# Limiting how many 256 KB weight pieces SyncE has in flight at the start of a cross-attention and feed-forward kernel

## The edit

Before piece m + 5 is issued, SyncE waits on the semaphore of piece m; the first five, and x in front of piece 2, go as before. The mask's issue waits for the last piece of unit 2, which is q 0, and so do all issues behind it, as SyncE takes them in order.

```diff
+DEPTH = 5
...
             sp.dma_start(cf[:], t["ctxT"]).then_inc(c_in, 16)
             for n in range(BY_CHUNKS):
                 for c in range(0, CHUNKS, GRAIN):
+                    if n * CHUNKS + c >= DEPTH:
+
+                        m = n * CHUNKS + c - DEPTH
+                        sp.wait_ge(chunk_in[m // CHUNKS][m % CHUNKS // GRAIN], 16)
                     if (n, c) == X_AT:
                         sp.dma_start(x[:], t["x"]).then_inc(x_in, 16)
                     sp.dma_start(raw[:, n, c:c + GRAIN], t["first"][n, c // GRAIN]).then_inc(chunk_in[n][c // GRAIN], 16)
+            sp.wait_ge(chunk_in[BY_CHUNKS - 2][-1], 16)
             sp.dma_start(mask_raw, t["mask"]).then_inc(mask_in, 16)
             for n in range(BY_CHUNKS, len(UNITS)):
                 unit(n)
```

## The program it belongs to

```python
def _L0_xattn_ref(query, key, value, position_ids, src_mask, Wq, Wk, Wv, Wo):   # B=16, S=64, E=512, H=32, KVH=8, D=128
    q = (query @ Wq).reshape(nb, q_len, H, D).transpose(0, 2, 1, 3)
    k = (key @ Wk).reshape(nb, q_len, KVH, D).transpose(0, 2, 1, 3)
    v = (value @ Wv).reshape(nb, q_len, KVH, D).transpose(0, 2, 1, 3)
    q = q * cos + _rotate_half(q) * sin
    k = k * cos + _rotate_half(k) * sin
    scores = jnp.einsum('bhqd,bhkd->bhqk', q, k) / jnp.sqrt(jnp.float32(D))
    scores = jnp.where(mask == 0, jnp.float32(-1000000000.0), scores)
    attn = jax.nn.softmax(scores, axis=-1)
    x = jnp.einsum('bhqk,bhkd->bhqd', attn, v)
    return x @ Wo

def _L0_ffn_ref(x, U1, V1, U2, V2, b1, b2):
    H = (x @ U1) @ V1 + b1
    gate, up = (H[..., :INTER], H[..., INTER:])
    return ((_silu(gate) * up) @ U2) @ V2 + b2

x = x + _L0_xattn_ref(_layernorm(x), ctx_4096, ctx_4096, pos, mask, Wq, Wk, Wv, Wo)
x = x + _L0_ffn_ref(_layernorm(x), U1, V1, U2, V2, b1, b2)
```

## Where the time went without the edit

| | before |
|---|---|
| time, median of 3 (range) | 109.81 us (109.75 to 110.88) |
| time of the profiled execution | 110.53 us |
| span of its slowest core | 108.7 us |
| TensorE busy | 98.8 us, 91% |
| VectorE busy | 75.1 us, 69% |
| ScalarE busy | 67.6 us, 62% |
| GpSimd busy | 28.4 us, 26% |
| read from HBM | 24.60 MB, 229 GB/s over the span |

### Its profile

One profiled execution on the slowest core, in us unless ns is written; L12 is line 12 of the kernel. 1 busy time (PEld: TensorE's weight loads), 2 busy tenths in 40 slices (PEclk: granted clock), 3 DMA queues, 4 the chain that ended last, 5 costly groups with the idle time before them and its releaser, 6 DMA issues.

```text
span 108.7 us, 1582 instructions; the slowest of 8 cores (106.9 to 108.7 us)
## 1 busy us (share of the span) xinstructions
PE 98.8 (91%) x520; PEld 73.0 (67%) x520; DVE 75.1 (69%) x127; ACT 67.6 (62%) x153; POOL 28.4 (26%) x28
## 2 busy tenths in 40 slices
PE   6956698896988999999999999999999999999980
PEld 6922243562837776768877768779686879899950
DVE  0037208731996998999999999966985885746521
ACT  5024143325884778999996969878969261566510
POOL 3031000492079802505441406060310200040000
PEclk9999999999999999999999999999999999999999
DMA  3596999999999999999997986405999850000002
GB/s 19 193 320 182 330 384 332 294 328 335 332 353 332 356 323 335 323 344 307 350 344 184 295 338 181 205 6 109 276 244 296 337 188 9 0 6 3 0 0 96
DMA packets 6615, 24.96 MB, mean 230 GB/s; under 512 B 1104, under 2 KB 1584, under 8 KB 4432
## 3 DMA queue, kind: packets, MB, share of 16 engines
q1 hardware_dynamic: 6416, 24.74, 71.2%
q0 software_dynamic: 48, 0.13, 0.4%
q10 hardware_dynamic: 144, 0.00, 0.1%
HBM read 24.60 MB, written 0.26 MB: 229 GB/s over the span
## 4 chain that ended last, share of the span: by engine, by line
PE 66%; DMA 12%; SPq 10%; DVE 4%; POOL 2%; issue 2%; ACT 1%; DVEq 0%
PE YB L594 22%; PE QB L594 17%; DMA raw<-wk_d 12%; SPq L219 9%; PE SB L635 6%; PE OB L658 5%; PE TQ L621 3%; PE OB L767 2%; POOL rot L254 2%; PE QB L774 2%; PE TP L645 2%; DVE wl L421 2%; PE OB L684 1%; DVE t L421 1%; PE SB L750 1%
## 5 line engine op out<-in xcount | busy, mean ns | idle before, releaser
L421 DVE TENSOR_TENSOR wl<-raw,wh 128x1024 fp32r<-128x1024 f32 (+1 forms) x33 | 38.3, 1196 | 4.5 <-ACT wh L290 4.5
L290 ACT ACTIVATE wh<-raw 128x1024 fp32r<-128x1024 f32 (+1 forms) x33 | 32.0, 1002 | 7.1 <-DMA raw<-first_d 2.2
L254 POOL TENSOR_TENSOR rot<-t 128x512 f32<-128x512 f32 x10 | 15.0, 1504 | 24.1 <-DVE t L421 24.1
L264 POOL TENSOR_TENSOR probs<-probs,rinv 128x256 f32<-128x256 f32 x8 | 8.9, 1108 | 27.4 <-DVE rinv L516 27.4
L594 PE MATMUL YB<-wh,oh 128*128 128x512 f32 x28 | 12.1, 431 | 0.0
L360 ACT ACTIVATE probs<-sm,rmax 128x64 f32<-128x64 f32 x32 | 10.7, 340 | 1.3 <-DVE rmax L511 1.2
L421 DVE TENSOR_TENSOR t<-QB,rope 128x512 f32<-128x512 f32 x16 | 10.2, 682 | 1.6 <-PE QB L594 1.5
L594 PE MATMUL YB<-wh,ol 128*128 128x512 f32 x28 | 11.1, 396 | 0.0
L594 PE MATMUL QB<-wh,xh 128*128 128x512 f32 x24 | 11.1, 462 | 0.0
L594 PE MATMUL YB<-wl,oh 128*128 128x512 f32 x28 | 11.1, 395 | 0.0
L635 PEld LDWEIGHTS SB<-kT,qT 128*128 128x128 f32 x64 | 8.2, 191 | 2.1 <-ACT qT L290 1.5
(11 more groups left out here) (116 smaller groups left out, 166.8 us busy)
## 6 DMA issues: line engine op xcount, KB each, us to landing
raw<-wo_d SPq DMA_DIRECT2D x8, 1024.0 KB, 7.9
raw<-wq_d SPq DMA_DIRECT2D x6, 1024.0 KB, 14.4
raw<-first_d SPq DMA_DIRECT2D x16, 256.0 KB, 9.2
v<-v_d SPq DMA_DIRECT2D x1, 1376.0 KB, 13.7
raw<-wk_d SPq DMA_DIRECT2D x1, 1024.0 KB, 12.7
raw<-wv_d SPq DMA_DIRECT2D x1, 1024.0 KB, 17.5
u<-u_d SPq DMA_DIRECT2D x1, 640.0 KB, 12.2
cf<-ctxT_d SPq DMA_DIRECT2D x1, 256.0 KB, 4.8
```

What stands on the lines that cost most here:

```text
L254: nc.gpsimd.tensor_tensor(rot[:, r % 2], t1[:, r % 2], t2[:, r % 2], ALU.add).then_inc(rot_ok, 1)
L264: nc.gpsimd.tensor_tensor(columns(g), columns(g), per_row(rinv, g), ALU.mult).then_inc(sm_ok, 1)
L290: return nc.scalar.activation(dst, src, ACT.Copy)
L421: return nc.vector.tensor_tensor(o, a, b, op)
```

## Measured

Change in run time: +2.8%.

The changed kernel took 113.75 us (median of 10 runs, 112.74 to 122.58), the kernel before 110.51 us (median of 10, 109.70 to 111.40). The ratio is 1.028 with a 95% interval of 1.0227 to 1.0334, about 3.1 us slower.

A forecast was written before the change was run, and what follows sets the result against it. The prediction took the first quarter to be bound by arrivals and the rest by TensorE. It added 0.4 us for the paced loads to 109.8 us, giving 110.2 us, range 108.7 to 111.4.

The forecast's parts named there:

- What bounds the start: First quarter: arrivals bind, through the piece issues to wk's 12.75 us transfer landing at 25.65; a shift reaches the end nearly whole.
- The turn of five pieces: Piece loads, five in flight: latency must stay under 4.8 us; at 4.9 to 5.1 us, two turns cost 0.2 to 0.6 us.
- the dip: Loads between 8 and 11 us: rate falls to 172, 216, 188 and 137 GB/s, against 311 around it.
- The wait in front of the mask and wk: wk issued near 18 instead of 12.90 us, behind four pieces whose 3.9 us of transfer hides its start; no cost added.
- The rest of my sum: Whole kernel: 109.8 us plus 0.4 us gives 110.2 us, with no further term.
- The way to a faster end: Loads at 8 to 11 us: if the deep queue makes the dip, 1.3 us less, 108.5 us; faster by over 1%: 0.24.

## Afterwards

### Why the prediction was wrong

I forecast 110.2 us, 0.4 us slower, in a range of 108.7 to 111.4. The kernel took 113.75, 3.1 us slower by the ratio.

**The main cause.** With only four or five of the 256 KB pieces outstanding when SyncE went on, the loads lost rate. Over 12 to 24 us the eight cores moved 266 GB/s each in the mean, for 333 before, 0.80 MB or 2.4 us of transfer less. The weights stream at full rate from there to 60 us, so the gap stays: the second value unit, v 1, lands 2.5 us later in the mean (32.9 for 30.4) and the mean span of the cores grows by 2.6 us (107.7 to 110.3). With more left outstanding the loss is gone: one wait in front of the mask, in the kernel before, cost 1.7% with four pieces outstanding and nothing (ratio 0.998, 0.992 to 1.003) with seven. Eight pieces in flight did not help while the mask's wait on the twelfth piece stayed (1.023), and moved 333 GB/s again without it.

How the rate is lost is known in part. The DMA engines were busy for 3% less of these 12 us, with 20% fewer bytes, so for the most part they did not stand idle: their packets took longer. With the one wait that left four pieces, 8 KB packets that started between 20 and 23 us took 0.49 us in the mean, with the one that left seven 0.37, in the kernel before 0.40. Why they took longer stays open, and two of the eight cores had the wait without the slow packets.

**What bounds the start: right, but wk was not the whole of it.** I said that the start is bound by arrivals and that a shift of the landing of the second key unit, wk, reaches the end nearly whole. On the mean core wk landed 2.0 us later (26.5 for 24.5), v 1 2.5, and the span grew by 2.6. With one wait in front of the mask on the twelfth piece, wk landed as before, at 24.5, and the kernel still took 1.7% longer, with v 1 0.7 us later: the units behind wk count too.

**The turn of five pieces: mechanism right, size wrong.** I saw that five in flight starve the transfers if a piece takes longer than five pieces' time, put that time at 4.8 us and a turn at 4.9 to 5.1 us, and so two turns at 0.2 to 0.6 us. Both figures were off. The 4.8 us came from a landing every 0.97 us, which is 270 GB/s and has the slow start and the dip in it; at the 333 GB/s that the kernel before moves from 12 us on, five pieces take 3.9 us. And a turn was longer: on the slowest core two turns took 5.85 and 5.57 us, the differences of the landings 6.69, 12.54 and 18.11. So the bound was not just touched but missed by far. The time of the first load was the wrong measure for a piece with four others in front of it. The twelfth piece landed about 1.1 us later in the mean of the cores: the mask goes as soon as it is there, at 16.9 us when only the mask waits and at 17.9 in the changed kernel. Five pieces in flight without the mask's wait gave a ratio of 1.0175 (1.009 to 1.026), 1.9 us, for my 0.4.

**The wait in front of the mask and wk, put at nothing: wrong.** I counted the four pieces in front of wk as 3.9 us of transfer that would hide its start, so that this wait cost nothing. Alone, in the kernel before, it gave a ratio of 1.017 (1.010 to 1.024). When the mask was issued, only 0.63 MB of the four pieces' 1.05 MB was still to start in the mean, 1.9 us at 333 GB/s: a piece is outstanding until it has landed, and 0.42 MB of these four had started to move before. That was still enough for wk's first packet to start, 1.4 us after its issue, before the last of the pieces had ended. What I had wrong is that the rate then holds: from 18 to 24 us it was 274 GB/s in the mean of the cores, against 348 with the wait on the ninth piece. The Trainium skill ("DMA: Bandwidth & Descriptors", section "Anatomy of one DMA — SWDGE (gpsimd) path") puts a fixed cost of about 2 us on a transfer beside its bytes, fitted for GpSimd's path, and says that most of it is the receipt of the write, after which the semaphore fires. In the kernel before, SyncE's first load of 256 KB took 2.9 to 4.8 us on the eight cores, where its bytes alone would take 0.8 us at 333 GB/s: the trace agrees that there is such a part, and shows 2.1 to 4.0 us of it.

**The rest of my sum: TensorE's clock was not in it.** Two cores of the same profiled execution tell its price. They started on wk within 0.25 us of each other. Core 0's timeline of TensorE (start, duration, what, in brackets the wait before), and its windows (from and to, busy time of the engines with TensorE's first, and at the end granted clock, DMA share and GB/s):

```profile
27.23 1.64 PE L600 MATMUL YB<-raw,cf 128*128 128x512 f32 x2 [1.91 <-DMA raw<-wk_d]
28.71 1.97 PE L641 MATMUL SB<-kT,qT 128*128 128x64 f32 x8
30.45 0.77 PE L600 MATMUL YB<-wh,ch 128*128 128x512 f32 x1
...
34.43 1.90 PE L600 MATMUL QB<-raw,xf 128*128 128x512 f32 x4
```

```profile
24.00:27.00 3.00, 1.32 (x8) 0.88 (x7) 0.00 (x0) 0.00 (x0) 1.34 (x2) 1.00 0.95 281
27.00:30.00 3.00, 2.77 (x8) 1.58 (x9) 1.79 (x2) 2.55 (x4) 0.00 (x0) 0.61 0.98 320
30.00:33.00 3.00, 3.00 (x10) 2.52 (x10) 2.18 (x6) 2.30 (x8) 0.00 (x0) 0.50 1.03 352
```

The same on core 1:

```profile
27.45 1.10 PE L600 MATMUL YB<-raw,cf 128*128 128x512 f32 x2 [2.16 <-DMA raw<-wk_d]
28.94 1.10 PE L641 MATMUL SB<-kT,qT 128*128 128x64 f32 x8 [0.39 <-ACT qT L296]
29.85 0.48 PE L600 MATMUL YB<-wh,ch 128*128 128x512 f32 x1
...
32.01 1.88 PE L600 MATMUL QB<-raw,xf 128*128 128x512 f32 x4
```

```profile
24.00:27.00 3.00, 1.30 (x8) 0.87 (x6) 0.00 (x0) 0.10 (x1) 1.22 (x2) 1.00 0.94 295
27.00:30.00 3.00, 2.16 (x11) 1.36 (x12) 1.57 (x2) 2.55 (x4) 0.00 (x0) 1.00 0.99 344
```

Both had been busy for 1.3 of the 3 us before, both waited about 2 us for wk, and core 0 alone then went on at 0.5, which is 1.2 GHz of 2.4. From the first product on wk (27.23) to the first of the next unit, q 2 (34.43), it took 7.20 us, core 1 4.56. Core 0 ended at 112.0 us, core 1 at 110.4, though it had wk later: with the 0.2 us of its start, 1.8 us for the clock. The Trainium skill ("TensorE: Matmul & The Clock Gate", section "What's actually happening") says that a gate halves the clock when TensorE has been little busy of late, which fits what came before the fall on core 0; why core 1 was spared, no row here shows. Since the metric is the slowest of eight cores, one hit is enough: in that execution the clock fell behind the wait for wk on cores 0 and 5 alone, and they were the two slowest, at 112.0 and 111.8 us, the next at 110.4. In seven of the nine executions of the changed kernel that are compared and whose cores are listed, the slowest core had a mean clock of 0.962 to 0.982; in 15 of the kernel before it had 0.980 to 1.000. The share of the clock in the 3.1 us can only be estimated: the seven took 113.68 us in the median, the other two, with 0.993 on the slowest core, 112.74 and 112.89, which puts it at about 0.9 us. Filler matmuls in the waits, meant to price it, gave 1.024 for 1.028, with intervals that overlap, and settled nothing.

**The way to a faster end: it did not exist.** I gave the dip of 137 to 216 GB/s at 8 to 11 us to the deep queue. Over 9 to 12 us the eight-core mean did rise, from 263 to 311 GB/s. But the two kernels that issue all sixteen pieces without a wait, as the kernel before does, and wait only in front of the mask moved 298 and 330 there. So the dip differs from one execution to the next with the same deep queue; and what the changed kernel gained there, 0.14 MB, it lost several times over behind it.

### What to carry to other kernels

A wait that paces loads is free as long as enough stays outstanding when it is released, and here that was seven or eight pieces of 256 KB, not four or five. Outstanding pieces have moved part of their bytes already, so count the bytes still to move. Take the time of a piece from a queue at that depth, and the time per piece from a stretch at full rate. When loads set the order of a kernel that streams weights at full rate, count bytes moved per stretch: over 12 to 24 us the busy share of the DMA engines stood at 0.98 in the mean while a fifth of the rate was gone. A late arrival can cost a second time, where TensorE's clock falls in the wait, and the slowest of eight cores pays it.

### What the runs showed of the hardware

- A piece of 256 KB took 4.9 to 5.7 us from issue to landing with five in flight, 6.8 to 7.4 us with eight, and 8.6 to 9.4 us in the kernel before (medians of each core); five in 5.2 us are 252 GB/s, near the 266 measured.
- A load issued behind others had its first packet 1.2 us (the mask) and 1.4 us (wk) after its issue, in the mean of the cores, in the kernel whose only added wait is the one on the twelfth piece.
- The DMA engines' busy share does not show slow packets: it was 0.98 for 1.01 while the rate fell from 333 to 266 GB/s.
- The half clock came after a wait of 1.91 us on one core and not after one of 2.16 us on another, in the same execution.
